# Routing scores of a decoder kernel: tokens on output rows instead of repeated route vectors

### What is the reference?

```python
xl = (x - mu) / jnp.sqrt(var + 1e-05) * ln_g + ln_b
q, k, v = jnp.split(xl @ wqkv_l, 3, -1)          # light branch, windows of 64
...
def route(rt, num):
    scores = jnp.einsum('bnd,d->bn', x, rt)      # two route vectors: rt_q and rt_kv
    idx = jnp.argsort(scores, axis=-1)
    ...
    return (sel_s, sel_i)                        # the last 256 of the order
sq, iq = route(rt_q, NQ)
skv, ikv = route(rt_kv, NKV)
rq = jnp.take_along_axis(x, iq[:, :, None], 1)
rkv = jnp.take_along_axis(x, ikv[:, :, None], 1)
```

### Which lines change?

The transposed X becomes the stationary operand, in blocks of 128 tokens, and the moving operand is two columns, the two route vectors; one PSUM bank then holds both scores of each token on the token's row, and VectorE copies them to `scol`. The rows for the comparison are made by transposing each score column repeated 128 times. All four turns of X come ahead of the scores, and both sets of rows ahead of the projections. The repeated route vectors `rtb` and the small transposes go. VectorE's copy of the scores comes ahead of the first low part of X, and ScalarE's order of casts and row copies differs.

```diff
@@ -110,7 +110,6 @@
         unseen = sb("unseen", [2, WIN], BF16)
         selden = sb("selden", [P])
         headm = sb("headm", [8])
-        rtb = sb("rtb", [2, DC, P])
         cols = sb("cols", [32])
         tinv = sb("tinv", [H])
         negc = sb("negc", [H])
@@ -352,7 +351,6 @@
         const_ready = sem("const_ready")
         ld_once = sem("ld_once")
         ld_routes = sem("ld_routes")
-        rtb_ready = sem("rtb_ready")
         xs_high = sem("xs_high")
         xs_split = sem("xs_split")
         ld_fc, ld_proj = sem("ld_fc"), sem("ld_proj")
@@ -465,40 +463,40 @@
 
 
 
-            def routes(k):
+            def route_scores():
+                if g.claim(V):
+                    pe.wait_ge(V.free, g.space(V))
+                s = g.bank(V)
+                for t in range(T):
+                    ins = accumulate(s[:, 2 * t:2 * t + 2], [(xT0[:, c, P * t:P * t + P], cols[:, 14 + c:18:2]) for c in range(DC)])
+                ins.then_inc(V.full, 1)
+                mark("scol", V)
+
+            def route_rows(k):
+                pe.wait_ge(V.free, g.total(V, marks["scol"][0]))
                 for n in range(NH):
                     if g.claim(V):
                         pe.wait_ge(V.free, g.space(V))
-                    accumulate(g.bank(V), [(rtb[:, k, c], xT0[:, c, NC * n:NC * n + NC]) for c in range(DC)]).then_inc(V.full, 1)
+                    s = g.bank(V)
+                    for j in range(T // NH):
+                        t = T // NH * n + j
+                        ins = pe.transpose(s[:, P * j:P * j + P], scol[:, k, t:t + 1].to_broadcast([P, P]), ident[:])
+                    ins.then_inc(V.full, 1)
                 mark("srow", V)
 
-            def columns_of(k):
-                pe.wait_ge(V.free, g.total(V, marks["srow"][k]))
-                if g.claim(V):
-                    pe.wait_ge(V.free, g.space(V))
-                for t in range(T):
-                    ins = pe.transpose(g.bank(V)[:, t:t + 1], Srow[0:1, k, P * t:P * t + P], ident[0:1, 0:1])
-                ins.then_inc(V.full, 1)
-                mark("scol", V)
-
-            turn(0, XN, A)
-            turn(1, XN, A)
-            pe.wait_ge(rtb_ready, 1)
+            for u in range(U):
+                turn(u, XN, A)
+            pe.wait_ge(ld_routes, 32)
             pe.wait_ge(ld_xT, 16)
-            routes(0)
-            turn(2, XN, A)
-            columns_of(0)
-            turn(3, XN, A)
+            route_scores()
+            route_rows(0)
+            route_rows(1)
 
             for n in range(NH):
                 pe.wait_ge(xt_ready, U // NH * (n + 1))
                 for m in range(2 * PAIRS):
                     if n == 0 and m % PAIRS == 0:
-                        if m:
-                            routes(1)
                         pe.wait_ge(wqkv_split, m // PAIRS + 1)
-                    if (n, m) == (1, 0):
-                        columns_of(1)
                     if g.claim(A):
                         pe.wait_ge(A.free, g.space(A))
                     s = g.bank(A)
@@ -1278,8 +1276,6 @@
                 act.activation(junkq[:, t], X[:, t], ACT.Square, accum_out=ss0[:, t:t + 1]).then_inc(ss_ready, 1)
 
             def route_rows(k):
-                if k:
-                    act.wait_ge(V.free, g.total(V, marks["scol"][0]))
                 for n in range(NH):
                     job = marks["srow"][k] - NH + 1 + n
                     act.wait_ge(V.full, job)
@@ -1289,20 +1285,15 @@
                 act.wait_ge(ld_wqkv[j], 16)
                 act.activation(wqkvP[:, 0, :, 512 * j:512 * j + 512], wqkv[:, :, 512 * j:512 * j + 512], ACT.Copy).then_inc(wqkv_high, 1)
 
-            act.wait_ge(const_ready, 1)
-            act.wait_ge(ld_routes, 32)
-            for k in range(2):
-                for c in range(DC):
-                    ins = act.activation(rtb[:, k, c], ones[:], ACT.Copy, scale=cols[:, 14 + 2 * k + c:15 + 2 * k + c])
-            ins.then_inc(rtb_ready, 1)
             high_scaled(0)
             high_scaled(1)
             weights_high(0)
+            high_scaled(2)
             route_rows(0)
+            high_scaled(3)
             weights_high(1)
-            high_scaled(2)
+            route_rows(1)
             weights_high(2)
-            high_scaled(3)
             for u in range(U):
                 act.wait_ge(ld_x[u], 16)
             act.wait_ge(const_ready, MASK_CONSTS)
@@ -1314,8 +1305,6 @@
                     if n == 0:
                         square(2 * m)
                         square(2 * m + 1)
-                if n == 0:
-                    route_rows(1)
                 for m in range(PAIRS):
                     act.wait_ge(A.full, g.take(A))
                     act.activation(kT[:, m, PAD + NC * n:PAD + NC * n + NC], g.bank(A), ACT.Copy).then_inc(A.free, 1)
@@ -1325,9 +1314,8 @@
                     for t in range(T):
                         act.activation(XS[:, 0, t], X[:, t], ACT.Copy, scale=rn0[:, t:t + 1]).then_inc(xs_high, 1)
 
-            act.wait_ge(V.free, g.total(V, marks["scol"][1]))
             for t in range(T + 1):
-                job = marks["scol"][1] + 1 + t
+                job = marks["srow"][1] + 1 + t
                 act.wait_ge(V.full, job)
                 act.activation(V1[:, t], V.bank(job - 1), ACT.Copy).then_inc(V.free, 1)
 
@@ -1583,6 +1571,8 @@
             dve.wait_ge(ld_routes, 32)
             scale_turned(0)
             normalise(U - 1, XN)
+            dve.wait_ge(V.full, g.take(V))
+            dve.tensor_copy(scol[:], g.bank(V)[:, 0:2 * T].rearrange("p (t k) -> p k t", k=2)).then_inc(V.free, 1)
             for u in range(1, U):
                 low_scaled(u - 1)
                 scale_turned(u)
@@ -1600,10 +1590,6 @@
             for k in range(2):
                 for n in range(NH):
                     g.take(V)
-                dve.wait_ge(V.full, g.take(V))
-                if k:
-                    dve.wait_ge(V.free, g.job(V) - 1)
-                dve.tensor_copy(scol[:, k], g.bank(V)[:, 0:T]).then_inc(V.free, 1)
                 dve.wait_ge(V.free, g.total(V))
                 if k == 0:
                     dve.wait_ge(dve_step, g.steps())
```

### What does the profiler show before the change?

The page is one execution under the profiler, slowest core; times in us unless marked ns, Lnnn a source line. Parts: engine busy times, 40 slices in busy tenths (PEclk is TensorE's granted clock), DMA queues, the critical chain, the costliest instruction groups (busy, mean ns, idle before and its releaser), DMA issues.

```text
span 485.7 us, 7059 instructions; the slowest of 8 cores (476.8 to 485.7 us)
## 1 busy us (share of the span) xinstructions
PE 400.7 (83%) x2728; PEld 285.1 (59%) x2728; DVE 299.6 (62%) x613; ACT 208.4 (43%) x431; POOL 116.7 (24%) x129
## 2 busy tenths in 40 slices
PE   1899989689899898989779699687999765576994
PEld 1467877366666588722157489576444343465883
DVE  5599978576767168757575889888022529413333
ACT  2476412566766000464306560288988303221300
POOL 3360100378676431000021023254000004001000
PEclk9999999899999599865598889798799867877999
DMA  7930070000000000000011000000000049700000
GB/s 194 277 115 0 0 216 2 1 2 2 1 8 1 1 1 1 26 2 0 16 51 23 1 0 1 0 1 3 0 1 1 1 96 274 254 0 1 0 2 22
DMA packets 17963, 19.42 MB, mean 40 GB/s; under 512 B 6402, under 2 KB 15277, under 8 KB 17930
## 3 DMA queue, kind: packets, MB, share of 16 engines
q1 hardware_dynamic: 16042, 16.34, 11.7%
q10 hardware_dynamic: 1888, 2.63, 1.8%
HBM read 18.71 MB, written 0.26 MB: 39 GB/s over the span
## 4 chain that ended last, share of the span: by engine, by line
PE 50%; DVE 19%; issue 13%; ACT 7%; POOL 6%; DMA 4%; SPq 1%; POOLq 0%; DVEq 0%; ACTq 0%
PE PS L418 24%; PE PS L882 4%; PE PS L870 4%; PE PS L626 3%; POOL R L1172 2%; ACT R L1364 2%; DVE R L1786 2%; DMA R<-in_xT_dram 2%; DMA R<-in_fside_dram 2%; PE PS L753 2%; PE PS L739 2%; PE PS L610 2%; DVE nm L1672 2%; DVE st L1517 2%; PE PS L588 2%
## 5 line engine op out<-in xcount | busy, mean ns | idle before, releaser
L1128 POOL TENSOR_TENSOR rstd<-ve,nhalf 128x2 f32<-128x2 f32 x21 | 15.7, 748 | 167.2 <-DVE ve L1524 167.2
L1364 ACT ACTIVATE R<-PS,nm 128x256 f32<-128x256 f32 x80 | 36.8, 474 | 27.5 <-DVE nm L1672 24.5
L1172 POOL TENSOR_TENSOR R<-R,rs 128x1024 f32<-128x1024 f32 x20 | 37.6, 1893 | 34.6 <-DVE rs L1679 34.6
L418 PE MATMUL PS<-R 128*128 128x256 f32 (+1 forms) x168 | 42.0, 410 | 3.6 <-issue 2.9
L418 PEld LDWEIGHTS PS<-R 128*128 128x128 f32 x168 | 33.7, 202 | 10.8 <-issue 5.0
L1689 DVE COPY R<-PS 128x512 f32<-128x512 f32 x40 | 27.3, 688 | 14.4 <-PE PS L610 14.2
L1672 DVE TENSOR_REDUCE nm<-PS 128x4 f32<-128x1024 f32 x20 | 24.4, 1225 | 17.2 <-PE PS L588 9.9
L1463 ACT ACTIVATE R<-PS 128x1024 f32<-128x1024 f32 x32 | 32.6, 1024 | 5.0 <-PE PS L870 3.0
L610 PE MATMUL PS<-ident,R 128*128 128x128 f32 x160 | 27.5, 298 | 5.3 <-POOL R L1172 5.3
L626 PE MATMUL PS<-R 128*64 128x128 f32 x320 | 27.7, 296 | 3.1 <-DVE R L1689 3.0
L1273 ACT ACTIVATE XT<-PS 128x512 fp32r<-128x512 f32 x12 | 7.1, 596 | 51.6 <-PE PS L433 51.6
(11 more groups left out here) (271 smaller groups left out, 880.0 us busy)
## 6 DMA issues: line engine op xcount, KB each, us to landing
R<-in_K_rwkv_dram SPq DMA_DIRECT2D x2, 1024.0 KB, 12.5
R<-in_V_rwkv_dram SPq DMA_DIRECT2D x2, 1024.0 KB, 13.7
R<-in_wqkv_l_dram SPq DMA_DIRECT2D x3, 512.0 KB, 12.4
R<-in_fside_dram SPq DMA_DIRECT2D x2, 616.0 KB, 7.9
X<-in_x_dram SPq DMA_DIRECT2D x4, 256.0 KB, 5.5
R<-in_xT_dram SPq DMA_DIRECT2D x1, 1024.0 KB, 10.7
R<-in_w_fcT_dram SPq DMA_DIRECT2D x1, 1024.0 KB, 11.0
R<-in_w_projT_dram SPq DMA_DIRECT2D x1, 1024.0 KB, 13.3
```

The lines of the kernel that those rows point to most:

```text
L418: ins = mm(dst, lhsT, rhs, start=(first and i == 0), stop=(last and i == len(pairs) - 1))
L1172: pool.tensor_tensor(E[:, i % 2, h:h + 4], E[:, i % 2, h:h + 4], rs[:, i % 2, h:h + 4].unsqueeze(2).to_broadcast([P, 4, KEYS]), ALU.mult). ...
L1364: ins = act.activation(E[:, i % 2, x], s[:, e, j], ACT.Exp, bias=nm[:, i % 2, x:x + 1], accum_out=sm[:, i % 2, x:x + 1])
```

### How fast was the old version?

| | before |
|---|---|
| time, median of 2 runs | 486.74 us (486.26 to 487.23) |
| the profiled execution's own time | 487.46 us |
| its span on the slowest core | 485.7 us (cores 476.8 to 485.7) |
| TensorE matmuls busy | 400.7 us, 83% |
| TensorE weight loads busy | 285.1 us, 59% |
| VectorE busy | 299.6 us, 62% |
| ScalarE busy | 208.4 us, 43% |
| GpSimd busy | 116.7 us, 24% |

### What happened to the run time?

Run time went up by 0.77%.

The changed kernel takes 491.15 us (median of 11 runs), the kernel before 487.28 us (10 runs). The ratio is 1.0077, with a 95% interval of 1.006 to 1.0094: slower by 3.9 us. The profiled execution took 488.96 us, its slowest core 487.2 us (core 6; cores 478.7 to 487.2). In some executions the cores of one die, or of both, show a lower granted clock and take longer, among them 13 of the 20 of the kernel with VectorE's copy of the scores moved back and the profiled one of the kernel with products added ahead of the scores; the ratios leave all of these out.

What follows compares the result with a forecast made beforehand. TensorE was taken to bound the kernel, VectorE about 1 us behind. Projections starting at 26.9 against 25.9, with VectorE's later comparisons about within its slack, gave plus 1 us: 487.6 us, range 485.2 to 489.8.

Steps and rivals of the forecast that it cites:

- the size of the delay: Whole kernel: the two effects nearly cancel, projections starting at 26.9 against 25.9, so plus 1 us.
- a slow pace that recovers: TensorE's 32 score weight loads: 4.2 us at 0.13 each, 7.7 if slow throughout; 6.3 taken, 14.6 to 20.9.
- the rival it named: TensorE's scores run at 0.13 us each, projections start at 24.8, time 485.6 us, not slower; no separate chance given.
- the first projection would start at 26.9: On TensorE: scores end at 20.9, plus 0.4 for VectorE's copy, plus 5.6 from low half to subtraction's end.
- The old value that this start was compared with, 25.9: TensorE's effective old projection start, counted as one block: 21.91, plus 3.4 second route product, plus 0.6 last transposes.
- about its slack: VectorE's comparisons start a little over 1 us later, about the 0.99 us it was idle waiting for TensorE.

### Why was the prediction wrong?

It forecast 487.6 us (485.2 to 489.8), 0.9 over the 486.74 us it had; 491.15 was measured, slower by 3.9 us and outside the range. That the copy's place would delay the stage was right. What failed is the size of the delay, put at 1 us: TensorE's value projections ended 3.5 us later, VectorE's one-hot rows 4.8 us later.

The main cause is one line's place. VectorE copies the route scores before it makes the first low half of X, and so stands idle for 7.8 us while TensorE makes them; the low halves, ScalarE's first cast of weights, GpSimd's subtraction, the projections and the comparisons all come later. With that copy alone moved behind the scaling of X, and the new products and transposes kept, the kernel takes 0.999 (0.9961 to 1.0019) of the time before, against 1.0077 for the change. The new way of making the scores cost nothing measurable beyond what it replaced.

Point by point (times are means over the cores of one profiled execution of each kernel, unless a core is named):

- That the scores would run at a slow pace that recovers, 6.3 us in all, was nearly right: 6.8 us, without recovery (TensorE's products took 352 ns, the median, up to the last at 20.8). With extra products ahead of them they took 3.9 us and the kernel 1.0034 of the time before; with half of the products left out, 3.4 us and 1.0005. TensorE: Matmul & The Clock Gate, in the Trainium skill, section "What's actually happening", says that "the default state is throttled, and activity releases the throttle". The trace agrees: the same products, 6.8 us or 3.6 us, by what the engine did before.
- That scores at 0.13 us each would make the kernel no slower (projections at 24.8, 485.6 us) was the rival it named. With the extra products ahead they ran at 0.12 us each and the projections began at 23.4, and the kernel still took 1.0034 (1.0006 to 1.0062) of the time before.
- That the first projection would start at 26.9, behind the copy, casts and subtraction, came out: 27.03 on core 6, 26.85 as the mean. The chain was right, the figure in part luck: the scores started at 14.17, not 14.6, and lasted 0.5 us longer than forecast.
- The old value that this start was compared with, 25.9, was the first step that failed. It was read from the slowest core of the kernel before, whose first projection began at 21.91; the mean of the cores was 20.78. The second route product and the small transposes, which in the kernel before came in between the projections, took 3.03 and 0.58 us from start to start, not 3.4 and 0.6. Counted ahead of the projections, as the forecast counts them, they put the old start at 24.4, and the delay is 2.5 us instead of 1.0.
- That TensorE, once at work on the projections, would keep its old pace was assumed without a reason, and also failed. The new wait left it idle for 2.2 us on core 6, and from 27.8 to 31.2 the granted clock was 0.50, that is 1.2 GHz; its products took 628 ns instead of 394. The projections of q and k lasted 1.1 us longer. With the 2.5 us this makes the 3.5 us by which the value projections ended later.
- That VectorE's comparisons would start "a little over 1 us" later, "about its slack", failed too. They started 3.1 us later and lasted 1.7 us longer, so that VectorE, with 0.98 us of slack, came 3.8 us late and overtook TensorE. Both chains were thus late by nearly the same: had one been on time, the other would still have put the end of the stage 3.5 or 3.8 us later. Filling TensorE's gap, which took the slow stretch away and let the value projections end 0.6 us sooner, left the kernel at 1.007: VectorE then set the end.
- Where the 1.7 us come from is seen in the trace, though no run isolated it. A VectorE operation that compares a block of 128 columns and multiplies it by a mask took 1.45 us and another 1.15, instead of 0.35, while GpSimd's last two subtractions ran (30.07 to 34.89); comparisons of one tensor with a column were no slower (1.13 us for 896 columns, 1.14 before). The prediction had not asked what GpSimd's later subtractions would meet. SBUF — State Buffer, in the Trainium skill, section "SBUF: two separate sides", says that a VectorE operation with two SBUF inputs and a GpSimd operation that reads SBUF lock each other out of a shared pair of ports. The trace agrees, the two-input comparisons alone being stretched, by 1.10 and 0.80 us. These 1.7 us are not the copy's doing: with the copy moved back the comparisons lasted as long (27.4 us), but started 4.5 us earlier than in the changed kernel, and nothing was lost.

In the kernel before, on core 7, GpSimd had finished those subtractions at 27.1, just before the comparisons began at 27.8, and the masked comparison took 0.35 us:

```profile
21.88 5.21 POOL L1140 TENSOR_TENSOR wqkvP<-R,wqkvP 128x1024 fp32r<-128x1024 f32 x2 [2.71 <-ACT wqkvP L1290]
27.83 1.28 DVE L1614 TENSOR_SCALAR_CACHE_REDUCE R<-R,scol 128x1024 bf16<-128x1024 f32 x1
29.04 0.35 DVE L1617 SCALAR_TENSOR_TENSOR R<-R,scol,upto 128x128 bf16<-128x128 f32 x1
```

### What carries over to other kernels?

When work is put at the head of an in-order queue, price what stands behind it in that queue, not only the work itself: here a copy of 0.17 us held VectorE for 7.8 us and, through ScalarE and GpSimd, delayed both chains that close the stage, TensorE's projections and VectorE's own comparisons. Compare starts on the mean of the cores, or the same core, never a forecast with the slowest core of the run before. And an engine said to have 1 us of slack has to be summed up to the same accuracy as the one ahead of it, with what its neighbours will now be doing at the same time.

### What did the runs show of the hardware?

- Thirty-two weight loads of 128x128 float32 with two moving columns took 6.8 us after sparse work of TensorE and 3.6 us after dense work (core 1 of the kernel with products added): 0.21 and 0.11 us each.
- While the changed kernel made these products on core 6 (14.4 to 21.2 us), the granted clock in its profile reads 1.00, although the products ran at the slow pace. The duration of a known product (352 against 251 ns) told the pace, and the clock column did not.
- On core 6 of the changed kernel TensorE was idle for 2.2 us, and 0.8 us after it went on the granted clock fell to 0.50 for 3.4 us. In the kernel with the copy behind the scaling the projections follow the rows without a gap. Its slowest core reads 1.00 from 24.5 to 32 us; 12 products in the first 3.5 us, against 19 in the next 4.0, show that the first ones were slow there as well, though for less long:

```profile
24.50:28.00 3.50, 3.50 (x12) 2.80 (x11) 3.37 (x7) 3.31 (x6) 2.68 (x2) 1.00 0.93 291
28.00:32.00 4.00, 4.00 (x19) 3.20 (x18) 4.00 (x13) 3.98 (x16) 3.53 (x7) 1.00 0.05 17
```
